# A graph network of four layers: the first step of a layer sorted like the others, and its early gathers regrouped

**Profile.** The page is one execution under the profiler, slowest core; times in us unless marked ns, Lnnn a source line. Parts: engine busy times, 40 slices in busy tenths (PEclk is TensorE's granted clock), DMA queues, the critical chain, the costliest instruction groups (busy, mean ns, idle before and its releaser), DMA issues.

```text
span 1356.5 us, 21551 instructions
## 1 busy us (share of the span) xinstructions
PE 1230.0 (91%) x7398; PEld 733.0 (54%) x7398; DVE 1071.6 (79%) x2179; ACT 515.1 (38%) x1063; POOL 831.2 (61%) x879
## 2 busy tenths in 40 slices
PE   3068999999996999999997999999998799999997
PEld 2044666666653566566643556665645366566653
DVE  7989888788779887777768977778767977877777
ACT  2052344343460334443371343444362143434333
POOL 5065666667237777777517777767706777776730
PEclk9558999999998999999998999999999799999999
DMA  6165666667557777766637777766736777776653
GB/s 231 68 210 169 180 187 193 192 188 199 168 169 210 211 211 214 203 198 196 216 120 220 211 211 212 211 194 189 243 112 194 212 212 212 210 202 197 197 189 115
DMA packets 90277, 260.49 MB, mean 192 GB/s; under 512 B 17546, under 2 KB 20330, under 8 KB 90164
## 3 DMA queue, kind: packets, MB, share of 16 engines
q0 software_dynamic: 69440, 227.60, 58.1%
q1 hardware_dynamic: 20724, 31.45, 6.9%
HBM read 245.89 MB, written 12.90 MB: 191 GB/s over the span
## 4 chain that ended last, share of the span: by engine, by line
PE 73%; DVE 14%; POOL 7%; issue 3%; DMA 1%; ACT 1%; DVEq 0%; POOLq 0%
PE y_ps L1771 26%; PE pair_ps L1723 18%; PE y_ps L1919 9%; PE h_ps L1872 8%; POOL rows L697 7%; DVE rows L1324 6%; PE uT_ps L1825 2%; PE uT_ps L1832 2%; PE uT_ps L1818 2%; DVE rows L1259 2%; PE y_ps L1930 1%; PE uT_ps L1807 1%; DMA rows<-node_table,src_fast 1%; PE y_ps L1794 1%; DVE src_onehot L1161 1%
## 5 line engine op out<-in xcount | busy, mean ns | idle before, releaser
L697 POOL DMA_INDIRECT rows<-node_table,src_fast x816 | 774.1, 949 | 341.2 <-issue 237.8
L1324 DVE SCALAR_TENSOR_TENSOR rows<-We_ps,negw_fast,rows 128x512 f32<-128x512 f32 x868 | 596.1, 741 | 29.1 <-DMA rows<-node_table,src_fast 28.6
L1771 PE MATMUL y_ps<-table_parts,src_onehot 128*128 128x512 f32 x1536 | 429.3, 415 | 0.0
L1771 PEld LDWEIGHTS y_ps<-table_parts,src_onehot 128*128 128x128 f32 x1536 | 271.2, 190 | 265.2 <-issue 140.1
L1723 PE MATMUL pair_ps<-rows,onehot 128*32 128x512 f32 x2504 | 350.8, 629 | 51.6 <-DVE rows L1324 49.3
L868 ACT ACTIVATE rows<-y_ps 128x512 f32<-128x512 f32 x384 | 229.7, 598 | 426.8 <-PE y_ps L1771 426.8
L1161 DVE TENSOR_TENSOR src_onehot<-y_ps,src_bc 126x256 fp32r<-126x256 f32 x384 | 152.5, 414 | 53.1 <-PE y_ps L1771 51.9
L1872 PEld LDWEIGHTS h_ps<-uT,W_sb 128*128 128x128 f32 x1152 | 133.9, 192 | 6.1 <-issue 3.4
L1872 PE MATMUL h_ps<-uT,W_sb 128*128 128x128 f32 x1152 | 134.9, 275 | 0.0
L1723 PEld LDWEIGHTS pair_ps<-rows,onehot 128*32 128x32 f32 x2504 | 53.4, 109 | 147.9 <-issue 92.6
L1919 PE MATMUL y_ps<-rows,hT 128*128 128x512 f32 x288 | 124.5, 593 | 0.0
(11 more groups left out here) (234 smaller groups left out, 891.9 us busy)
## 6 DMA issues: line engine op xcount, KB each, us to landing
rows<-node_table,src_fast POOLq DMA_INDIRECT x816, 3.7
node_table<-rows SPq DMA_DIRECT2D x29, 256.0 KB, 2.3
src_onehot<-near_ws SPq DMA_DIRECT2D x384, 2.0 KB
x_now<-x_pad SPq DMA_DIRECT2D x10, 512.0 KB, 7.2
W_sb<-W SPq DMA_DIRECT2D x4, 1024.0 KB, 5.8
rows<-W SPq DMA_DIRECT2D x16, 256.0 KB
out<-rows SPq DMA_DIRECT2D x8, 256.0 KB
node_table<-rows SPq DMA_DIRECT2D x8, 224.0 KB
```

Source lines behind the costliest of these rows:

```text
L697: nc.gpsimd.indirect_dma_start(rows[:, slot, :], None, source, bass.IndirectOffsetOnAxis(places[:, t:t + 1], 0)).then_inc(landed[q], 16)
L1324: last = nc.vector.scalar_tensor_tensor(rows[:, slot, :], We_ps[:, :], negw_fast[:, t:t + 1], rows[:, slot, :], ALU.mult, ALU.max)
L1771: last = nc.tensor.matmul(y_ps[k % 2][:, :], src_onehot[:, 2 * (k % ONEHOTS) + b, :], table_parts[:, part, 2 * kind_of(k) + b, :], start=( ...
```

**Old kernel.**

| what | value |
|---|---|
| time, median of 3 runs | 1360.46 us |
| the profiled execution: time, span | 1358.4 us, 1356.5 us |
| PE busy | 1230.0 us, 91% |
| DVE busy | 1071.6 us, 79% |
| ACT busy | 515.1 us, 38% |
| GpSimd busy | 831.2 us, 61% |
| gathers from the table or x, x816 | 774.1 us busy, 0.949 us each |
| early gathers, x36 | 38.4 us busy, 1.066 us each |
| products that rebuild near tiles, x1536 | 429.3 us busy |
| steps 2 to 8 of layers 1 to 3, one step in the chain of waits | 27.3 us |
| granted clock of TensorE, mean | 0.954 |

**Reference program.**

```python
# N = 1250 nodes, D = 512, E = 40000 edges sorted by dst, L = 4 layers
def _gine_layer(x, src, dst, edge_attr, eps, We, be, W1, b1, gamma, beta, W2, b2):
    e = edge_attr @ We + be
    m = jax.nn.relu(x[src] + e)
    agg = jax.ops.segment_sum(m, dst, num_segments=x.shape[0])
    h = ((1.0 + eps) * x + agg) @ W1 + b1
    mu = jnp.mean(h, axis=0)
    var = jnp.mean(jnp.square(h - mu), axis=0)
    h = (h - mu) * jax.lax.rsqrt(var + BN_EPS) * gamma + beta
    h = jax.nn.relu(h)
    return jax.nn.relu(h @ W2 + b2)

for l in range(L):
    x_l = _gine_layer(x_l, src, dst, edge_weight1, eps[l], We[l], ...)
return _layernorm(x + x_L)
```

**Patch.** Step 0 is sorted as well. Each of its four runs of eight tiles has two near tiles, four tiles whose sources all lie in the six blocks that the dense stage writes first (the last block and blocks 0 to 4), and two tiles of the rest. In the later steps runs have three and two near tiles by turns, so that the sort's 128 lanes still suffice. So there are 88 near tiles a layer instead of 96, and 225 gathers instead of 217. The sixteen early tiles are whole: they need no row of zeros, no products and no additions afterwards. They are gathered in groups; the first waits for six written blocks, three others for eight, nine and ten staged ones. In layer 0 nothing is gathered from x, and all gathers begin once the sort is done. The first seven one-hot pairs of a layer are made in the dense stage, and the reserved rows are loaded there.

```diff
-    SORTED = range(1, BLOCKS - 1)
+    SORTED = range(BLOCKS - 1)
-    REST_TILES = LONG - KINDS
-    LAST_OF_MOVES = {7: LONG * P - P, 8: REST_TILES * P, 9: P}
+    EARLY_TILES = 4
+    REST_TILES = LONG - 2
+    def nears(run):
+        return 3 if run >= LONG_A_STEP and run % 2 == 0 else 2
+
+    IN_FIRST = [[(2, 4, 2, 4), (3, 1, 0, 1), (0, 5, 3, 5), (6, 7, 6, 7)],
+                [(2, 4, 2, 4), (3, 1, 0, 1), (6, 5, 3, 5), (0, 7, 6, 7)]]
...
     def is_near(i, tile):
-        return i in SORTED and tile % LONG < KINDS
+        return i in SORTED and tile % LONG < nears(LONG_A_STEP * i + tile // LONG)
+
+    def is_early(i, tile):
+        return i == 0 and 2 <= tile % LONG < 2 + EARLY_TILES
...
-    EARLY = [(6, [13, 12]), (7, [11, 10, 3]), (8, [0, 1, 2]), (9, [4, 5, 6, 7])]
-    WRITTEN = [written for written, _ in EARLY] + [BLOCKS]
+    WRITTEN = [6, BLOCKS]
...
-            pool.wait_ge(src_loaded, 16)
-            pool.wait_ge(src_padded_ready, 1)
-            for q in FROM_X:
-                gather_quad(q, 0, 0, x_pad[:, :], src_padded)
...
+            PACED = {1: 8, 4: 9, 5: 10}
+
             def gather_early(l):
-                pool.wait_ge(zero_written, 16)
-                pool.wait_ge(early_src_ready, 1)
-                for q in EARLY_QUADS:
+                for q in range(QUADS):
                     pool.wait_ge(quad_summed[q], BLOCKS * l + 1)
-                for g, (written, slots) in enumerate(EARLY):
-                    pool.wait_ge(table_written[g], written_count(g, l + 1))
-                    pool.wait_ge(x_updated, BLOCKS * (l - 1) + written + 1)
-                    for slot in slots:
-                        k = EARLY_COLUMNS[slot]
-                        nc.gpsimd.indirect_dma_start(
-                            rows[:, slot, :], None, table[:, :],
-                            bass.IndirectOffsetOnAxis(early_src[:, k:k + 1], 0)).then_inc(early_landed[slot], 16)
+                pool.wait_ge(table_written[0], written_count(0, l + 1))
+                pool.wait_ge(lo_ready, PARTS_A_LAYER * l + parts_done(WRITTEN[0] - 1))
+                if l:
+                    pool.wait_ge(x_updated, BLOCKS * (l - 1) + WRITTEN[0] + 1)
+                else:
+                    pool.wait_ge(sort_act, NEGW_FAST_READY)
+                    pool.wait_ge(sort_dve, NEAR_W_READY)
+                for q in range(QUADS):
+                    if l and q in PACED:
+                        pool.wait_ge(staged, BLOCKS * l + PACED[q])
+                    gather_quad(q, 0, True)
...
                 for l in range(L):
-                    if l:
-                        gather_early(l)
+                    gather_early(l)
                     layer_begins(l)
-                    for i in range(BLOCKS):
+                    pool.wait_ge(lo_ready, PARTS_A_LAYER * (l + 1))
+                    for q in range(QUADS):
+                        gather_quad(q, 0, False)
+                    for i in range(1, BLOCKS):
                         for q in range(QUADS):
...
                             pool.wait_ge(quad_summed[q], BLOCKS * l + i + 1)
-                            gather_quad(q, l, i, table[:, :], src_fast)
+                            gather_quad(q, i, False)
...
             def messages(q, l, i):
                 dve.wait_ge(landed[q], landed_count(q, l, i))
-                if l == 0 and i == 0 and q in FROM_X:
-                    for slot, tile, _ in STEPS[i][q]:
-                        last = nc.vector.tensor_tensor(rows[:, slot, :], be_ps, rows[:, slot, :], ALU.add)
...
-                        if l and i == 0:
-                            if q == 0:
-                                add_early(l, 0)
...
             def edges(l):
-                if l:
-                    make_place(0)
+                if l == 0:
+                    dve.wait_ge(src_bc_ready, SPREADS)
+                    for k in MATCHED[l][-1]:
+                        make_src_onehot(l, k)
+                    dve.wait_ge(sort_act, NEGW_FAST_READY)
+                    w_onehots(0)
+                make_place(0)
...
                     for k, b in enumerate(ORDER):
                         if k < BLOCKS - 1:
                             add_b2(k, b)
+                            if k == 0:
+                                dve.wait_ge(tile_gathered, TILES_A_LAYER * (l + 1))
                             nc.vector.scalar_tensor_tensor(table_stage(b), y_stage(b), 0.0, be_bc[:, :],
                                                            ALU.max, ALU.add).then_inc(staged, 1)
+                            if k == 0:
+                                for m in MATCHED[l + 1][-1]:
+                                    make_src_onehot(l + 1, m)
...
-                        if 0 < k <= len(ADD_ORDER) - len(AGAIN):
-                            make_early_onehot(ONEHOT_ORDER[k - 1])
...
-                    if l and i == 0 and q < 2:
-                        make_early_rows(l, 8 + 2 * q)
-                        make_early_rows(l, 9 + 2 * q)
```

More of the change, by code:

```diff
@@ L98, in gnn_layers, with kind_from, first_quads @@
     CHOSEN = P
[L99 removed]
+    EARLY_TILES = 4
+    EARLY_CHOSEN = EARLY_TILES * P
     KEY_BITS, NODE_SHIFT = 17, 6
     MOVES = 10
[L102 to L113 removed]
+    KINDS = 3
+    FIRST_RUNS, LATER_RUNS = slice(0, LONG_A_STEP), slice(LONG_A_STEP, LONG_RUNS)
+    THREE_RUNS, TWO_RUNS = slice(LONG_A_STEP, LONG_RUNS, 2), slice(LONG_A_STEP + 1, LONG_RUNS, 2)
+    THIRDS = (LONG_RUNS - LONG_A_STEP) // 2
+    LANES_OF = [(0, LONG_RUNS), (LONG_RUNS, 2 * LONG_RUNS), (3 * LONG_RUNS, 3 * LONG_RUNS + THIRDS)]
+    REST_LANES = (2 * LONG_RUNS, 3 * LONG_RUNS)
+    EARLY_LANES = (3 * LONG_RUNS + THIRDS, 3 * LONG_RUNS + THIRDS + LONG_A_STEP)
+    REST_TILES = LONG - 2
+    assert EARLY_LANES[1] == P
+    def kind_from(pair):
+        return P * NEAR_BLOCKS[2 * pair] - MARGIN
+    near_ws = nc.dram_tensor("near_ws", (P, 2, P), fp32, kind="Internal").ap()
+    LONG_WINDOWS = [0, 1, LONG, LONG + 1]
+    def nears(run):
+        return 3 if run >= LONG_A_STEP and run % 2 == 0 else 2
+    IN_WINDOW = [[0, 3, 1, 2], [4, 5, 6, 7], [2, 0, 3, 1], [4, 5, 6, 7]]
+    IN_FIRST = [[(2, 4, 2, 4), (3, 1, 0, 1), (0, 5, 3, 5), (6, 7, 6, 7)],
+                [(2, 4, 2, 4), (3, 1, 0, 1), (6, 5, 3, 5), (0, 7, 6, 7)]]
+    def first_quads():
+        return [[(4 * q + win, PAIR * (q // 4) + LONG * (win // 2) + IN_FIRST[q // 4][q % 4][win], win)
+                 for win in range(WINDOWS)] for q in range(QUADS)]
     def sorted_quads():
@@ L154, in gnn_layers @@
     MATCHED = [matched_at(l) for l in range(L)]
+    FIRST_MATCHED = len(MATCHED[0][-1])
     ORDER = [BLOCKS - 1] + list(range(BLOCKS - 1))
-    ZERO_ROW = N
-    EARLY = [(6, [13, 12]), (7, [11, 10, 3]), (8, [0, 1, 2]), (9, [4, 5, 6, 7])]
-    WRITTEN = [written for written, _ in EARLY] + [BLOCKS]
[L160 to L169, removed]
+    WRITTEN = [6, BLOCKS]
+    EARLY_BLOCKS = ORDER[:WRITTEN[0]]
+    assert sorted(EARLY_BLOCKS) == [0, 1, 2, 3, 4, BLOCKS - 1]
     PLACES = [(part, b) for part in range(PARTS) for b in range(2)]
@@ L177, in parts_done @@
         return sum(m <= k for m in IN_PARTS)
[L180 to L185, removed]
     ONEHOTS = 10
[L188 to L191, removed]
+    ELSEWHERE = [{tile for tile in range(STEP) if is_near(i, tile)} for i in range(BLOCKS)]
+    LANDINGS = [[[16 * sum(tile not in ELSEWHERE[i] for _, tile, _ in quad) for quad in STEPS[i]]
                  for i in range(BLOCKS)] for l in range(L)]
@@ L235, in gnn_layers, with spare @@
         starts = early(3, C * P)
-        edge_at = early(2, C * P + T_PAD, SORTED_TILES).rearrange("p (r j) -> p r j", j=LONG)
+        def spare(slot, n, at=0):
+            return rows[:, slot:slot + -(-(at + n) // D), :].rearrange("p s d -> p (s d)")[:, at:at + n]
         def by_run(k):
-            return early(k // 2, SORTED_TILES * (k % 2), SORTED_TILES).rearrange("p (r j) -> p r j", j=LONG)
-        def all_lanes(array):
-            return array.rearrange("p r j -> p j r").unsqueeze(2).to_broadcast([P, LONG, KINDS + 1, LONG_RUNS])
@@ L246, in gnn_layers, with by_lane, lane_runs @@
-        moves, keys, weights = [
-            src_bc[:, LONG * 4 * k * (KINDS + 1) * LONG_RUNS // P:LONG * 4 * (k + 1) * (KINDS + 1) * LONG_RUNS // P, :].bitcast(fp32)
-            .rearrange("p a b -> p (a b)").rearrange("p (j t r) -> p j t r", j=LONG, t=KINDS + 1) for k in range(3)]
+            return spare(6, SORTED_TILES, SORTED_TILES * k).rearrange("p (r j) -> p r j", j=LONG)
+        def by_lane(k):
+            return spare(2 * k, LONG * P).rearrange("p (j n) -> p j n", j=LONG)
+        def lane_runs(array, lanes, times=1):
+            a, z = lanes
+            return array[:, :, a:z].rearrange("p j (t r) -> p j t r", t=times)
@@ L528, in gnn_layers, with by_turn, rest_lanes, placings @@
         NEAR_SPREADS = len(SPREAD)
-        SPREAD += [(k, k + EACH) for k in range(0, len(EARLY_COLUMNS), EACH)]
         SPREADS = len(SPREAD)
         def fast_tiles(array):
```

(125 more changed lines are left out.)

339 lines of the change are left out of this document (113 added, 226 removed).

**Forecast.** GpSimd's issue of gathers was taken to bound the kernel where the change acts. Layers 1 to 3 add 7 us and layer 0 adds 10.6: +18 on 1360.5, so 1378 us, range 1366 to 1393.

**After the run.** Slower: a run takes 1.6% more time than it did.

The changed kernel takes 1381.27 us (median of 8 runs, 1378.43 to 1382.43) against 1359.24 us before (8 runs, 1357.4 to 1362.31). The ratio is 1.0156, with a 95% interval from 1.0142 to 1.017: 22 us slower. The profiled execution has a span of 1379.6 us, 23.1 us more than before.

A forecast was written before the change was run, and what follows sets the result against it.

The forecast's parts named there:

- GpSimd's issue bounds the layer: Where the change acts: one gather starts 1.25 us after the other, 0.95 busy and 0.30 between; the stream hardly rests.
- PE's relief ends off the path: Sorted steps: a step of PE shortens by about 2 us, but 22 gathers take 27.5 us, so PE waits for gathers.
- Eight more gathers, less the waits, for layers 1 to 3: Eight gathers add 10.0 us; 6.3 of slot waits and 1.3 of table wait go: about 2.4 a layer, 7 for three.
- From last gather to first early one nothing changes.: Stretch around the dense stage, from a layer's last gather to the next first early gather: no change in time.
- Layer 0: All 225 gathers start after a sort about 4 us longer; dense stage at 375 us against 364.6, so 10.6 more.
- the 2 us for slots: Layer 0: about 2 us added for slots at the start, bringing 373.2 to 375 us.
- the 13.4 us from last gather to dense stage: Layer 0: the stretch after the last gather, added as 13.4 us in the sum of 373.2 us.
- The other side: Between gathers: the 0.30 us shrinks once PE frees slots sooner; at 1.22 us a gather, 28 us back, ending at 1350.

**Why the prediction was right.**

The prediction was 1378 us (1366 to 1393), slower at 0.81; 1381.27 us was measured. It had the direction, the mechanism and nearly the size, but two of its terms missed, one each way, so part of its closeness is luck: layer 0 was put 3.7 us too high, and against that stand 6.1 us ahead of the early gathers that it put at nothing.

**The main cause of the loss.** GpSimd can issue one gather of 128 rows every 1.25 us (0.95 us busy, 0.30 us between), and from the first to the last gather of a layer it was already issuing nearly without rest. The change moves eight tiles a layer from PE to this engine, 225 gathers instead of 217. With only those eight gathers a layer taken out of the changed kernel again, and every other engine doing the same work, it took 1342.55 us (one run), 38.7 us less and 17 us less than the kernel before. The step of the prediction that GpSimd's issue bounds the layer held. A second cost, 28 us, shows in the timelines alone, as no run undid it: sixteen gathers of layer 0 no longer run beneath the sort (20.0 us at 1.25 each), and the rest begin 8.1 us later. What the change gained against both is GpSimd's waits for slots, 29 us in layer 0 and 6 in each other layer.

**That PE's relief ends off the path.** Held. In the steps of the changed kernel GpSimd needs 22 x 1.25 = 27.5 us, and PE was busy for 25.7 us of one such step; with half of the near tiles' products left out, PE was 127 us less busy and the kernel took 1379.21 us, 2.1 us less, which is within the spread of the changed kernel's runs. In the kernel before, the same edit gave 41.9 us, because there GpSimd waited 57.8 us for slots that PE freed late, and those waits fell to 9.9 us. So fewer products for near tiles bring what GpSimd waits for slots, and no more.

**Eight more gathers, less the waits, for layers 1 to 3.** Held: from first to last gather in a layer the prediction's terms make 10.0 - 6.3 - 1.3 = 2.4 us a layer, and the traces show 2.4 to 2.6 us more (278.8 to 279.3 us became 281.4 to 281.8).

**"From last gather to first early one nothing changes."** This step failed. The first early gather started 25.0 us after the dense stage before, and 27.0 us after the change, in each of three layers: 6.1 us in all. Before, the first early gathers waited for six blocks in the table; the changed code has them wait as well for the low parts of these blocks (the second part of their values, which DVE computes), which the diff shows and the prediction didn't price. With that wait moved behind the first eight gathers the first one came 2.0 us earlier, but the kernel took 1379.4 us, no gain that can be told, since the seventeenth gather waits for the whole table; and the table was late, because four small loads that wait for DVE had been put ahead of the last three blocks' writes in SyncE's queue. With the loads behind the writes as well it took 1374.59 us, 6.7 us less than the changed kernel. The stretch ahead of this one, from last gather to dense stage, is 3.5 us longer over layers 1 to 3 in the profiled run, and the prediction let it stand too. It goes with TensorE's clock: the stretch took 14.45 us at a mean granted clock of 0.76 and 14.24 us at 0.88, and in the kernel with eight fewer gathers once 16.62 us at 0.79 (in the kernel with the loads behind the writes, 13.19 us at 0.76), while at 1.00 it took 11.8 to 13.3 us in every trace. In both kernels with the old order of tiles the clock was 1.00 in all of these stretches; in the changed kernel and its variants it was below that in 4 of 20. Whether PE's new idle time brings this about no run here separates.

**Layer 0.** The mechanism held, the size was 3.7 us too large. The prediction had GpSimd begin at 79.5 us, after the longer sort, and the dense stage at 375 us, 10.6 us later than before. The dense stage began at 371.50 us, 6.9 us later. The gathers began at 78.70 us instead of 70.56, with 24 more of them than before in this stretch (30.0 us), while 30.2 us went away, 29.0 of them waits for slots: the last one started 7.9 us later than before. So the start was put 0.8 us too late, and the 2 us for slots weren't there. Nor was 1.1 of the 13.4 us from last gather to dense stage, and that was a misreading: 13.4 us is counted from the gather issued at 667.15 us, which was the last but one. From the last one it is 12.19 us, and it was 12.31 us in layer 0 of the changed kernel.

```profile
668.40 0.95 POOL L697 DMA_INDIRECT rows<-node_table,src_fast  x1 [0.30 <-issue]
```

**The other side.** The prediction's strongest way to a faster kernel was that the 0.30 us between gathers would shrink once slots come free earlier. They didn't: 896 of the gaps sum to 276.5 us, 0.31 us each. The Trainium skill, page "DMA: Bandwidth & Descriptors", section "SWDGE vs HWDGE vs iDMA", says that for a DMA issued from GpSimd, indirect ones too, software on GpSimd computes the descriptors. This case's trace agrees with that: GpSimd is busy for 0.95 us with each gather, and it was 0.95 us as well for one that followed 38.39 us of idle.

**What to carry to other kernels.**

When two engines share work, look at the pace of the one with small busy time too: GpSimd was busy for only 62% of the span, but from the first to the last gather of a layer it had no room left, since each gather takes 0.30 us more than its busy time. Count what a change puts on each engine per stage, and credit relief of the other only with the waits that it ends.

A queue that issues in order passes every wait on: before a DMA with a late dependency is put between two that others wait for, ask who stands behind it. When one wait is taken away, look for the next one on the same stream before the gain is booked.

**What the runs showed of the hardware.**

GpSimd issued one gather of 128 rows every 1.25 us, and it did so right after 38.39 us of idle as well as in the middle of a stream.

Some gathers at the end of the dense stage hold GpSimd for 1.09 to 1.38 us instead of 0.95. Table writes under way do not explain all of them: two such gathers began more than 5 us after the last table write had been issued. What slows them is open.

SyncE's queue was held for 11.6 us by one load's wait, with four writes behind it that became ready between 400.5 and 406.9 us. The Trainium skill, page "DMA: Bandwidth & Descriptors", section "Anatomy of one DMA — SWDGE (gpsimd) path", says that a semaphore wait happens on the issuing sequencer before dispatch and not on the DMA engines. The trace agrees: no table write is issued between 397.4 and 411.95 us. With the loads behind the writes, and the first early gathers released sooner, the kernel took 1374.59 us instead of 1381.27.
